# Up products of the routed experts as three float32r products, their weights split during the fourth MLP, and the last stage in another order

**Profiler page.** How to read it: one execution, slowest core, us unless ns; L and a number is a source line. 1 busy time by engine, 2 the same in 40 slices (tenths; PEclk the granted TensorE clock), 3 DMA queues, 4 the chain that set the end, 5 groups by cost and what they waited for, 6 DMA issues and landing times. The chain is left out here.

```text
span 542.5 us, 7239 instructions
## 1 busy us (share of the span) xinstructions
PE 458.7 (85%) x2150; PEld 360.6 (66%) x2158; DVE 368.2 (68%) x1061; ACT 245.7 (45%) x449; POOL 147.6 (27%) x149
## 2 busy tenths in 40 slices
PE   1117899569999979999999999899998899997980
PEld 1115578446867857877886777688777588886860
DVE  6998648997448996754786867878868444351172
ACT  2205836354366436346315433562452454864540
POOL 4563314131000230000000001023336014457771
PEclk9999989798999989999999999999999999999995
DMA  8511031100030000690000000023232323226494
GB/s 280 188 30 29 31 97 40 39 1 1 0 98 0 1 0 1 211 266 1 1 1 0 2 1 0 8 77 113 82 114 78 117 69 114 96 98 204 117 370 123
DMA packets 32967, 42.00 MB, mean 77 GB/s; under 512 B 3484, under 2 KB 26783, under 8 KB 32930
## 3 DMA queue, kind: packets, MB, share of 16 engines
q1 hardware_dynamic: 28642, 32.61, 19.8%
q0 software_dynamic: 3744, 8.42, 4.3%
q10 hardware_dynamic: 544, 0.52, 0.3%
HBM read 24.98 MB, written 18.39 MB: 80 GB/s over the span
## 5 line engine op out<-in xcount | busy, mean ns | idle before, releaser
L623 PE MATMUL acc<-w_down,act_s 128*128 128x256 f32 x384 | 90.5, 382 | 1.0 <-DVE act_s L1317 1.0
L623 PEld LDWEIGHTS acc<-w_down,act_s 128*128 128x128 f32 x384 | 73.3, 192 | 12.8 <-DVE act_s L1317 1.4
L599 PE MATMUL ring<-xt_h,up_l 128*128 128x512 f32 x160 | 72.0, 450 | 3.1 <-DVE xt_l L1285 1.7
L1521 POOL TENSOR_TENSOR rstd<-var_eps,minus_half 128x4 f32<-128x4 f32 x16 | 17.6, 1101 | 202.8 <-DVE var_eps L1121 202.8
L600 PE MATMUL ring<-xt_l,up_h 128*128 128x512 f32 x160 | 64.6, 404 | 0.0
L601 PE MATMUL ring<-xt_h,up_h 128*128 128x512 f32 x160 | 64.5, 403 | 0.0
L1035 ACT ACTIVATE act_s<-ring 128x512 f32<-128x512 f32 x48 | 28.6, 596 | 53.0 <-PE ring L601 52.7
L1324 DVE TENSOR_TENSOR act_s<-ring,act_s 128x512 f32<-128x512 f32 x32 | 22.0, 687 | 36.4 <-PE ring L601 25.3
L662 PE MATMUL ring<-up_e,act_s 128*128 x184 | 44.3, 383 | 1.9 <-issue 1.8
L594 PE MATMUL ring<-small,xn 128*128 128x128 f32 x160 | 24.4, 304 | 23.1 <-DVE xn L1136 23.1
L1548 POOL DMA_INDIRECT x_rows<-main_a,slots x32 | 31.4, 980 | 45.2 <-ACT main_a L1056 37.9
(11 more groups left out here) (266 smaller groups left out, 977.4 us busy)
## 6 DMA issues: line engine op xcount, KB each, us to landing
main_b<-x_rows SPq DMA_DIRECT2D x22, 257.0 KB, 2.7
x_rows<-v_t SPq DMA_DIRECT2D x1, 3983.5 KB, 16.8
up_l<-y_rows SPq DMA_DIRECT2D x5, 512.0 KB, 5.6
x_nat<-in_x SPq DMA_DIRECT2D x8, 256.0 KB, 6.6
stage<-in_w_mlp SPq DMA_DIRECT2D x8, 256.0 KB, 2.6
up_e<-in_w_moe SPq DMA_DIRECT2D x8, 256.0 KB, 2.7
x_rows<-v_t SPq DMA_DIRECT2D x1, 1927.5 KB, 22.4
out_x<-x_nat SPq DMA_DIRECT2D x6, 256.0 KB, 4.1
```

Source lines behind the costliest of these rows:

```text
L599: pe.matmul(out, wl, xh, start=first, stop=False, skip_group_check=True)
L623: last = pe.matmul(acc[t // 2][:, t % 2, :], act_s[n % RING][:, tok], w_down[:, u, :], start=u == 0 and t % 2 == 0, stop=final, skip_group ...
```

**Starting point.**

| what | value |
| --- | --- |
| time, median of 3 runs (lowest to highest) | 543.36 us (542.61 to 546.34) |
| the profiled execution's own time | 545.32 us |
| its span in the profile | 542.5 us |
| TensorE matmul busy (PE) | 458.7 us, 85% of the span |
| TensorE weight load busy (PEld) | 360.6 us, 66% |
| VectorE busy (DVE) | 368.2 us, 68% |
| ScalarE busy (ACT) | 245.7 us, 45% |
| GpSimd busy (POOL) | 147.6 us, 27% |
| experts' up products (L662), PE | 44.3 us in 184 instructions |

**Computes.**

```python
scores = jax.nn.sigmoid((xf @ gate_w.T).astype(jnp.float32))
_, sel = jax.lax.top_k(scores + expert_bias[None, :], K)          # K = 2 of E = 8
top_scores = jnp.take_along_axis(scores, sel, axis=1)
...
rin = xf[tok_idx] * sc_sorted[:, None].astype(x.dtype)             # 4096 rows of 256
for e in range(E):
    m = (sorted_exp == e)[:, None].astype(rin.dtype)
    h = jax.nn.silu(rin @ w1[e].T) * (rin @ w3[e].T)               # the up products, 256 -> 2 x 128
    out_sorted = out_sorted + m * (h @ w2[e].T)                    # the down product, 128 -> 256
routed = jnp.zeros((N, D), x.dtype).at[tok_idx].add(out_sorted)
shared = jax.nn.silu(xf @ sw1.T) * (xf @ sw3.T) @ sw2.T
return (routed + shared).reshape(B, S, D)
```

**Change tried.** The experts' up products are made as three float32r products each, as the MLP's are. For that, ScalarE copies each expert's up weights into a high part (in the room of the MLP's low weights) and GpSimd subtracts it from the weights, in place, for the low part; the weights are loaded expert by expert as the fourth MLP gets past its own units. The transposed rows of each pair are split too: ScalarE copies the high part out of PSUM, and VectorE subtracts it for the low part. In LAST the steps of group 3's routing stand earlier with respect to the "blk" steps, and the send of group 3 comes after "blk" 8 rather than after "blk" 10. The room for rows fetched at the end is moved to other buffers. Three pieces of the diff (names of semaphores, the new homes of the last fetched tiles) are left out here.

```diff
@@ -195,10 +195,9 @@
 }
 
 LAST = """mlp_out 3 0, attn_in 3 0, shared 0 0 1, shared 1 0, shared 2 0, attn_in 3 1, shared 1 1, shared 2 1,
-    attn_in 3 2, blk 0 0 1,
-    attn 3 0 1 2 3, blk 0 2, attn 3 4 5 6 7, blk 0 3 4, attn 3 8, blk 0 5, attn 3 9 10, moe_in 3 0, blk 0 6, moe_in 3 1,
-    blk 0 7, moe_in 3 2, blk 0 8, moe 3 0, blk 0 9, rows 3 12 13, moe 3 1, place 3 0 1, blk 0 10,
-    rows 3 14 15, place 3 2, send 3 12 13 14 15, blk 0 11, blk 0 12 13 14 15 16 17 18 19 20,
+    attn_in 3 2, blk 0 0 1, attn 3 0 1 2 3, blk 0 2, attn 3 4 5 6 7, blk 0 3, attn 3 8, blk 0 4, attn 3 9 10, moe_in 3 0,
+    blk 0 5, moe_in 3 1, blk 0 6, moe_in 3 2, blk 0 7, moe 3 0, blk 0 8, rows 3 12 13, place 3 0 1, rows 3 14, moe 3 1,
+    rows 3 15, send 3 12 13 14 15, blk 0 9, place 3 2, blk 0 10 11 12 13 14 15 16 17 18 19 20,
     fetch 0 0 1 2 3 4 5, blk 0 21, gather 0 0, blk 0 22, gather 0 1, blk 0 23, gather 0 2, blk 0 24, gather 0 3, blk 0 25,
     gather 0 4 5, blk 0 26, shared 3 0 1, fetch_tile 1 0 1 2 3, gather_tile 1 0 1 2 3"""
 
@@ -209,8 +208,10 @@
         SCHED.append(("mlp", f, part))
         if f == 0 and 1 <= part <= MLP_UNITS - 2:
             SCHED.append(("split", 0, part + 1))
+        if f == NG - 1 and 2 <= part <= IC + 2:
+            SCHED.append(("expert", 0, part - 2))
         if f == NG - 1 and LAG + 2 <= part < LAG + 2 + IC:
-            SCHED.append(("expert", 0, part - LAG - 2))
+            SCHED.append(("expert_down", 0, part - LAG - 2))
         if part in PLAN[("mlp", f)]:
             SCHED += steps(PLAN[("mlp", f)][part])
 SCHED += steps(LAST)
@@ -402,15 +403,17 @@
         to_send = [main_a[k % 2][:, :, :].rearrange("p s n -> p (s n)")[:, k // 2 * ROW:(k // 2 + 1) * ROW]
                    for k in range(SENDS)]
         x_blocks = [main_b_words[:, k * 2 * ROW:(k + 1) * 2 * ROW].rearrange("p (j d) -> p j d", j=2) for k in range(4)]
-        x_block_t = [act_s[k][:, :].rearrange("p (c n) -> p c n", c=C) for k in range(2)]
+        x_block_h, x_block_l = ([half[:, k, :].rearrange("p (c n) -> p c n", c=C) for k in range(2)] for half in (xt_h, xt_l))
+        expert_h, expert_l = up_l, up_h
         y_blocks = [act_s[2], act_s[3], v_t[0], v_t[1]] + [
             kv_sum[:, MAIN_FIRST[g] + 2:MAIN_FIRST[g] + GT, :].rearrange("p b m -> p (b m)")[:, 0:GN] for g in (1, 2)]
         hid_blocks = [rows[:, :, :].rearrange("p r n -> p (r n)") for rows in (pairs, pair_rep)]
         hid_block_t = [pair_d[:, :, :].rearrange("p r n -> p (r n)"), k_r[1][:, :]]
-        fetch_words = [up_l[:, k * 2 * GN:(k + 1) * 2 * GN].bitcast(F32) for k in range(UPS // (2 * GN))] + [
-            words[:, :, :].rearrange("p h n -> p (h n)") for words in (q_f, gate_s)]
+        fetch_words = [words[:, :, :].rearrange("p s n -> p (s n)")[:, 0:2 * GN] for words in main_a] + [
+            pad[:, 0:2 * GN] for pad in (er_pad, xt_f_pad, q_pad, gate_pad)]
         y_fetched = [words.rearrange("p (t k d) -> p t k d", t=2, k=2) for words in fetch_words]
-        tile_homes = [y_fetched[len(y_fetched) - 1], y_fetched[0]]
+        tile_homes = [act_s[k][:, :].rearrange("p (k d) -> p k d", k=2) for k in range(2)] + [
+            y_fetched[0][:, t, :, :] for t in range(2)]
 
 
         bank_full = [sem(f"bank_full{k}") for k in range(BANKS)]
...
@@ -659,8 +666,11 @@
                 bank = open_bank(key)
                 for j, e in enumerate(experts):
                     for c in range(C):
-                        last = pe.matmul(bank[:, j * 2 * P:(j + 1) * 2 * P], x_block_t[n % 2][:, c, j * P:(j + 1) * P],
-                                         up_e[:, bass.ds(e * UP + c * 2 * P, 2 * P)], start=c == 0, stop=c == C - 1)
+                        cols = bass.ds(e * UP + c * 2 * P, 2 * P)
+                        rows = slice(j * P, (j + 1) * P)
+                        last = three_pass(bank[:, j * 2 * P:(j + 1) * 2 * P], x_block_h[n % 2][:, c, rows],
+                                          x_block_l[n % 2][:, c, rows], expert_h[:, cols], expert_l[:, cols],
+                                          c == 0 and j == 0, c == C - 1)
                 close_bank(key, last)
 
             def transpose_hidden(n):
@@ -897,7 +907,8 @@
                 elif kind == "blk":
                     n = part
                     if n == 0:
-                        pe.wait_ge(experts_loaded, 32 * NE)
+                        pe.wait_ge(downs_loaded, 16 * NE)
+                        pe.wait_ge(ups_low, NE)
                     if n < PAIRS:
                         transpose_blocks(n)
                     if 1 <= n <= PAIRS:
@@ -1055,6 +1066,11 @@
                         act.activation(to_send[n % SENDS][:, D:].bitcast(U32), home[:, t, k:k + 1], ACT.Copy)
                         act.activation(to_send[n % SENDS][:, 0:D], x_nat[:, b, :], ACT.Identity, bias=row_bias[:, t, k:k + 1],
                                        scale=row_scale[:, t, k:k + 1]).then_inc(rows_scaled, 1)
+                elif kind == "expert" and part > 0:
+                    x = part - 1
+                    cols = slice(x * UP, (x + 1) * UP)
+                    act.wait_ge(ups_loaded[x % 2], 16 * (x // 2 + 1))
+                    act.activation(expert_h[:, cols], up_e[:, cols], ACT.Copy).then_inc(ups_high, 1)
                 elif kind == "blk":
                     n = part
                     if n == 0:
@@ -1065,9 +1081,9 @@
                         if n >= 2:
                             full(act, (("blk", n - 2), "U"))
                         wide = pair_blocks(n) * P
-                        act.activation(x_block_t[n % 2][:, :, 0:wide],
+                        act.activation(x_block_h[n % 2][:, :, 0:wide],
                                        bank[:, :].rearrange("p (c n) -> p c n", c=C)[:, :, 0:wide],
-                                       ACT.Copy).then_inc(free_sem(key), 1)
+                                       ACT.Copy).then_inc(block_high, 1)
                     if 1 <= n <= PAIRS:
                         bank = full(act, (("blk", n - 1), "U"))
                         if n >= 3:
@@ -1464,6 +1480,15 @@
                         dve.wait_ge(blocks_loaded[n % 4], 16 * (n // 4 + 1))
                         dve.tensor_copy(block_home[:, n, 0:pair_blocks(n)].unsqueeze(2),
                                         x_blocks[n % 4][:, 0:pair_blocks(n), D:].bitcast(U32)).then_inc(home_ready, 1)
+                    n = part
+                    if n < PAIRS:
+                        wide = pair_blocks(n) * P
+                        bank = full(dve, (("blk", n), "T"))
+                        dve.wait_ge(block_high, n + 1)
+                        dve.tensor_tensor(x_block_l[n % 2][:, :, 0:wide],
+                                          bank[:, :].rearrange("p (c n) -> p c n", c=C)[:, :, 0:wide],
+                                          x_block_h[n % 2][:, :, 0:wide].bitcast(F32),
+                                          ALU.subtract).then_inc(free_sem((("blk", n), "T")), 1)
                     n = part - 1
                     if 0 <= n < PAIRS:
                         wide = pair_blocks(n)
...
@@ -1533,6 +1558,12 @@
                     pool.tensor_tensor(y, y, by_token(ee_a[c][:, 1, :]), ALU.mult).then_inc(y_ready, 1)
                 elif kind == "split":
                     split_low(part)
+                elif kind == "expert" and part > 0:
+                    x = part - 1
+                    cols = slice(x * UP, (x + 1) * UP)
+                    pool.wait_ge(ups_high, x + 1)
+                    pool.tensor_tensor(expert_l[:, cols], up_e[:, cols], expert_h[:, cols].bitcast(F32),
+                                       ALU.subtract).then_inc(ups_low, 1)
                 elif kind == "clear":
                     pool.wait_ge(k_ready, NSEQ)
                     pool.memset(spare_row[:, 0:D], 0.0)
@@ -1632,11 +1663,16 @@
                     sp.wait_ge(wsplit_l, MLP_UNITS)
                     sp.dma_start(stage[0][:, :], io["w_moe"][0][:, 0:UP]).then_inc(shared_loaded, 16)
                     sp.dma_start(w_shared_down, io["w_moe"][0][:, UP:]).then_inc(shared_loaded, 16)
-                elif kind == "expert":
+                elif kind == "expert" and part < NE:
+                    e = part
+                    full(sp, (("mlp", NG - 1), "B", e))
+                    if e >= 2:
+                        sp.wait_ge(ups_low, e - 1)
+                    sp.dma_start(up_e[:, e * UP:(e + 1) * UP], io["w_moe"][1 + e][:, 0:UP]).then_inc(ups_loaded[e % 2], 16)
+                elif kind == "expert_down":
                     e = part
                     sp.wait_ge(down_done, unit_of(NG - 1, e) + 1)
-                    sp.dma_start(up_e[:, e * UP:(e + 1) * UP], io["w_moe"][1 + e][:, 0:UP]).then_inc(experts_loaded, 16)
-                    sp.dma_start(w_down[:, e, :], io["w_moe"][1 + e][:, UP:]).then_inc(experts_loaded, 16)
+                    sp.dma_start(w_down[:, e, :], io["w_moe"][1 + e][:, UP:]).then_inc(downs_loaded, 16)
```

(12 more changed lines are left out.)

**Predicted.** TensorE, mostly waited for, would finish about 10 us earlier (7 from products, 3 from idling), but GpSimd's scatters set the end: near 525 us instead of 531.0, 6 us sooner. Predicted 537.5 us, between 531 and 544.5.

**Outcome.** New time over old: 1.0045, so close to no change.

The changed kernel takes 548.25 us in the median of 42 runs (544.97 to 551.46), the kernel before 545.87 us in 42 runs beside it (542.61 to 551.21). The ratio is 1.0045 with a 95% interval of 1.0029 to 1.0062: slower by 2.4 us, where 6 us less were forecast. The profiled execution took 548.4 us, its span is 546.2 us, 3.7 us more than before.

A forecast was written before the change was run, and what follows sets the result against it.

The forecast's parts named there:

- The step that failed: Splits of weights and rows: put on ScalarE, GpSimd and VectorE, said to have room there, counted as nothing.
- GpSimd's line of indirect transfers: Last stage: GpSimd works without rest from 515.9 to 531.0 us and sets the end; forecast to end near 525 us.
- four more scatters: GpSimd, last stage: scatters left to do after the earlier sends, at 1.1 to 1.4 us each.
- Sends 7 us sooner: Last stage: group 3's sends behind GpSimd at about 483 us rather than 490 us.
- The term that was mis-sized: TensorE, last 110 us: a full pair's up products cost 0.3 us less than 1.73 us, 7 us over 23 pairs' worth.
- The strongest way to the other side: Up products: register-address issue or longer copy-and-subtraction chain sets 2.2 us or more a pair, 551 us; slower by over 1%: 0.10.

**Why the prediction was wrong.**

Forecast were 537.5 us, 5.9 us less than before, in a range of 531 to 544.5 us; the kernel became 2.4 us slower (548.25 against 545.87 us, ratio 1.0045, 1.0029 to 1.0062).

**The step that failed** is the one that gave the splits of weights and rows into high and low parts to ScalarE, GpSimd and VectorE, "which have room there", and counted nothing for them. The main cause of the outcome lies in it: GpSimd's eight subtractions for the low parts of the experts' weights, 1.27 us each, hold VectorE in the fourth MLP. Without them, ScalarE copying the weights a second time in their place, the kernel took 541.89 us, a ratio of 0.9912 (0.9885 to 0.9939) to the kernel before: they cost 1.33%, 7.3 us, and turn a gain into a loss. With the eight subtractions replaced by fills with zeros, at the same place and behind the same waits, the ratio was 0.9885 (0.9815 to 0.9955). So the loss does not come from the loads, from the copies on ScalarE, or from the waits around GpSimd's work. A fill takes 0.52 us, so GpSimd was less occupied too; what speaks for the holding is that the same VectorE instructions were long beside the subtractions and not beside the fills. The traces show the way it takes: six VectorE instructions with both inputs in SBUF last 8.0 us longer in all (0.42 us become 2.21 us, 0.18 become 1.94), TensorE waits 4.1 us more for what they make, and the granted clock is 0.83 over the 10 us behind the first of these waits, where it was 1.00, which costs an estimated 1.7 us. The fourth MLP takes 91.4 us instead of 85.7, and 85.7 us again without the subtractions. Of the 7.3 us the profiles place 5.7 there; the rest is not traced. Busy shares said nothing of this: GpSimd was busy 27% and VectorE 68% of the span, but in that MLP TensorE waits for VectorE at several places.

**What was right, and what was luck.** The forecast had the end set by GpSimd's line of indirect transfers, with four more scatters behind sends that come sooner. That is what happened: from first send to last scatter it takes 50.1 us with 38 transfers and 55.6 us with 42, and four scatters fewer made the changed kernel 4.3 us faster (ratio 0.9967, 0.9931 to 1.0003), though only 2.2 us of that show in this stretch. The size of the gain does not follow from the forecast's terms. Sends 7 us sooner, and four scatters of 1.1 to 1.4 us behind them, end the line 1.4 to 2.6 us sooner, near 529 us, and not 6 us sooner near 525. With the subtractions away the time was 0.88%, 4.8 us, under the kernel before, of 5.9 forecast, but that this comes near is in part luck: in the profile of that run the first send is 8.2 us sooner behind the fourth MLP, the stretch from there to the last scatter 4.6 us longer, so that from the fourth MLP's last down product to the last scatter it is 115.4 us against 119.0, 3.6 us less.

**The term that was mis-sized** is TensorE's. A pair's up products were put at 0.3 us less; they are 0.22 us less (1.51 us against 1.73). Three waits for the rows' low parts from VectorE, 2.6 us in all, for which nothing was counted, take part of it back, and what TensorE is spared behind group 3's first send does not reach the end. With one product instead of three TensorE was busy 20.0 us less, and the kernel only 5.2 us faster (ratio 0.995, 0.9916 to 0.9985). The new order alone, with float32 products and no splits, had a ratio of 0.9934 (0.9909 to 0.996). The order with the three products and without the subtractions, at 0.9912, can't be told from that, so a gain of the three products themselves is not shown. The order's own gain is not settled either: with products and splits in place, going back to the old order changed the ratio only from 1.0045 to 1.0058, and the runs of the order alone had a mean granted clock of 0.972 against 0.968.

**The strongest way to the other side** was named as products that take their weights from addresses in registers, at 2.2 us or more a pair, or a longer chain behind each transposition that sets the same pace. Neither happened: a pair took 1.51 us. The kernel became slower by a path that the forecast had set to zero.

**What to carry to other kernels.**

Before elementwise work is moved to GpSimd, look at what VectorE does at those moments: where it reads two SBUF tensors and stands on the chain of waits, a GpSimd instruction that reads SBUF can hold it up, here by 1.1 to 1.8 us in five of six cases, with subtractions of 1.27 us, and so lengthen the chain, whatever the busy shares say. Put such work on ScalarE if it can be a copy, or at a moment when VectorE works out of PSUM or waits: of the eight subtractions two held nothing, the one at 365.39 us, beside VectorE instructions with at most one input in SBUF, and the one at 399.04 us, while VectorE waited for TensorE. And where one engine issues a line of transfers of fixed cost at the end, count the transfers behind the last one that matters: bringing that one forward by reordering puts others behind it.

**What the runs showed of the hardware that was not expected.**

- By the records, a VectorE instruction that reads two SBUF tensors can be held even when it starts before the subtraction: gate_pad began at 370.99 us, the subtraction on GpSimd at 371.63 us, and gate_pad ended at 373.20 us, 0.3 us after the subtraction, instead of taking 0.42 us. Whether GpSimd began in truth sooner than its record says is not shown; the record before it, of a send, ends at 371.61 us.
- A fill by GpSimd of the same 128x512 words (0.52 us) held none: the VectorE instructions with two SBUF inputs beside it took 0.22 and 0.42 us as ever.
- Indirect transfers on GpSimd start every 1.27 us (sends) to 1.29 us (scatters) when the next one is ready, 0.96 to 0.98 us busy and 0.30 us between, in each of these kernels.
- Float32r products with 256 moving columns start every 0.117 us at the full clock, half of the 0.23 us of those with 512.
